# Strip-tiled scores in two small-head attentions of an eight-core Trainium2 vision tower

## Chip, cores and metric

One Trainium2 chip (trn2), all eight NeuronCores, one launch. The metric is device microseconds of the slowest core. Every core computes its own 8 of the 64 images with all the weights, and nothing is exchanged between cores.

## What is computed

The reference is a patch embedding followed by two layers. Only these parts matter here:

```python
h = embed(x)                                  # 64 images, 37 tokens each, D = 192
h = h + attention_0(layernorm(h))             # 12 heads of 64, causal softmax
h = h + ternary_ffn(layernorm(h))             # quantised, hidden 512
h = h + attention_1(layernorm(h))             # 12 heads of 16, rope, (erf(s)+1)*causal / sum
x = layernorm(h)
x = x + attention_2(layernorm(x))             # 12 heads of 16, softmax over all tokens
x = x + moe(layernorm(x))                     # 8 experts, top 2, hidden 768, gelu
out = h + x
```

The text calls attention_1 the second attention and attention_2 the third. In both a head has only 16 dimensions. For the second, each head takes a strip of 32 rows: the 16 rotated elements and their 16 swapped partners. For the third, the second 16 rows of each strip are zeros. So 12 heads make 3 groups of 128 rows with 4 heads in each.

## The kernel before

A core's 8 images of 37 tokens are 4 tiles of R = 74 tokens (two images each). Tiles 0 and 1 are half 0, tiles 2 and 3 are half 1. Projections are made for a half at a time, everything else for a tile. PSUM is one tensor `ps` of 8 banks. Tile i uses banks 2i and 2i+1 for its scores, so a half owns 4 banks.

The program is written engine by engine. Each engine runs its instructions strictly in the order of one string in `ORDER` (lines 50 to 82), a token naming a step and its tiles (`scores1.01` is step scores1 for tiles 0 and 1). Engines meet only at hand-written semaphores (`A1[...]` for the second attention, `A2[...]` for the third). No planner is involved: what stands behind a waiting instruction on its engine waits too.

Second attention, for one half:
- TensorE: `projections1` (K at L524/L525 through `project`, swapped K, Q, then V at L528/L529), `scores1` (L717), `weighted1` (L680), `outputs_turned` (L688), `outputs` (L695).
- VectorE: `queries_keys1` multiplies K and swapped K by the rope tables (L1296). It then writes the queries into `Qz1` (L1304): for each of the 4 heads of a group a copy of all 128 rows in which only that head's 32 rows are not zero (`rope_q` holds the table times a mask). GpSimd adds the two key parts (L439).
- `scores1(i)` then contracts all 128 rows: 4 matmuls per tile with the keys of a group as weights and 148 or 296 padded query columns moving.
- ScalarE: `erfs(i)` (L1019) reads a tile's two banks; VectorE: `weights1` (L1316) adds 1 and masks. `weighted1(i)` writes bank 2i.

Third attention, for one half:
- TensorE: `projections2` (Q, K, V), `scores2` (L738, one mask matmul of 444 columns per bank, and L741, 12 matmuls per tile, padded queries as weights and 74 key columns moving), `turned` (L600, 12 transposes per tile into the tile's own two score banks), `weighted` (L680).
- ScalarE: `keys_values2` makes the padded queries with 4 activations scaled by the head mask `quarter` (L1026), copies K (L1031), and `values_out` copies V (L1007). `exponentials` (L889) and `turned_out` (L894) work on half tiles.
- VectorE: `softmax_in` (L1172 and L1178): the peak of every head, then two subtractions, one per bank, each signalling `A2["less"]`.

Around these steps the orders are, on TensorE:

```text
turn3.0 hturn.2 turn3.1 hturn.3 proj1.1 down.23 scores1.01 turn3.23 proj1.3 weight1.01 scores1.23
oturn1.01 oproj1.01 weight1.23 oturn1.2 oproj1.2 oturn1.3
oproj1.3 turn5.01 proj2.1 turn5.23 scores2.0 proj2.3 scores2.12 turn2.0 scores2.3 turn2.12 weight2.01 oturn2.0
weight2.2 turn2.3 oproj2.0 oturn2.12 weight2.3 oproj2.1 oturn2.3 turn6.0 oproj2.23 turn6.1 logits.0 turn6.23
```

and on ScalarE `proj2_out.3 exp2.0 scores2.2 exp2.1 turn2_out.0 exp2.2 turn2_out.12 scores2.3 exp2.3`, where the step scores2 is the rounding of expert weights (L985, L988). On VectorE it is `y5.23 softmax2.0123 norm2.012`. The experts (L782 onwards) start when the router's logits are there. They are mostly TensorE.

Of the kernel before, what the change touches and what calls it, by code (L numbers as in the profile page):

```python
# [19 lines left out]
R = IPT * S  # L20
# [83 lines left out]
def build_program(nc, t):  # L104
    ctx = ExitStack()
    with ctx:
# [58 lines left out]
        rope_q = put(fix, "rope_q", [128, 4, R], F32)  # L165
        rope_k = put(fix, "rope_k", [128, 2, R], F32)
        allowed = put(fix, "allowed", [R, R], F32)
        quarter = put(fix, "quarter", [128, 4], F32)
# [63 lines left out]
        Qz1 = put(r, "Qz1", [128, T, NH, R], F32)  # L232
# [72 lines left out]

        def cols(i):
            return slice(i * R, (i + 1) * R)
# [13 lines left out]
        def _(sp):  # L321
# [12 lines left out]
            for n, dst in (("rope_q", rope_q), ("rope_k", rope_k), ("allowed", allowed), ("quarter", quarter), ("proj", proj)):  # L334
                sp.dma_start(dst[tuple(slice(None) for _ in dst.shape)], t[n]).then_inc(IN["rope"], 16)
# [162 lines left out]
        def _(pe):  # L498
# [95 lines left out]

            def turned(A, src, i):
# [81 lines left out]
            def weighted(A, ready, i):  # L677
                pe.wait_ge(A["pt"], ready * (i + 1))
                for n in range(NH):
                    mm = nc.tensor.matmul(ps[0:R, 2 * i, n * (HE + 1):(n + 1) * (HE + 1)],  # L680
                                          Pt1[:, i, n * R:(n + 1) * R], V1[:, i, n, :], start=True, stop=True)
                mm.then_inc(A["pv"], 1)
# [17 lines left out]
            def projections1(half):  # L700
                pe.wait_ge(*after(L3, "xt", 2 * half + 1))
                if half == 0:
                    pe.wait_ge(IN["w3"], 32)
                    pe.wait_ge(IN["rope"], 16 * 5)
# [5 lines left out]
            def scores1(i):  # L710

                pe.wait_ge(A1["qz"], 3 * (i // 2 + 1))
                pe.wait_ge(A1["kt"], i // 2 + 1)
                pe.wait_ge(A1["vo"], i // 2 + 1)
                for a, b in ((0, 4), (4, 6), (6, 8), (8, 12)):
                    at = a % 6 * R
                    mm = nc.tensor.matmul(ps[0:R, 2 * i + a // 6, at:at + (b - a) * R], KT1[:, a // 4, cols(i)],  # L717
                                          Qz1[:, i, a:b, :], start=True, stop=True)
# [14 lines left out]
            def scores2(i):  # L733
                pe.wait_ge(A2["qz"], 4 * (i // 2 + 1))
                pe.wait_ge(A2["kt"], i // 2 + 1)
                pe.wait_ge(A2["vo"], i // 2 + 1)
                for b in range(2):
                    nc.tensor.matmul(ps[0:R, 2 * i + b, 0:HR], query_rows[:, 1, :], key_cols[:, :], start=True, stop=False)  # L738
                    for m in range(6):
                        n = 6 * b + m  # L740
                        mm = nc.tensor.matmul(ps[0:R, 2 * i + b, m * R:(m + 1) * R], Qz1[:, i, n, :],  # L741
                                              KT1[:, n // 4, cols(i)], start=False, stop=(m == 5))
# [8 lines left out]
            def router_logits(i):  # L751
# [3 lines left out]
                for n, (k, wt) in enumerate(products(router_h, router_l, 0, E)):  # L755
# [6 lines left out]
                     "turn3": of_layer(turn_rows, L3), "proj1": odd(projections1), "scores1": scores1,  # L762
                     "weight1": weighted1, "oturn1": of_layer(outputs_turned, A1), "oproj1": of_layer(outputs, A1, 0),
                     "turn5": of_layer(turn_rows, L5), "proj2": odd(projections2), "scores2": scores2,
                     "turn2": of_layer(turned, A2, prob1), "weight2": of_layer(weighted, A2, 2),
# [74 lines left out]
        def _(act):  # L840
# [713 lines left out]
```

## Time and profile before

| | |
|---|---|
| runs of the kernel before | 262.76, 262.02, 262.26 us; median 262.26 |
| the profiled execution, its own time | 262.23 us |
| its span on the slowest core (core 6) | 260.4 us |
| spans of the eight cores | 256.8 to 260.4 us |
| TensorE busy in the span | 223.9 us (86%) |
| VectorE, ScalarE, GpSimd busy | 155.1, 125.9, 114.3 us |
| TensorE in the chain that ended last | 72% of the span |
| mean granted TensorE clock, core 6 | 0.893 |

The 1.8 us between the span and the run's time lie around the first and the last instruction. All times in the rows are microseconds from the start of core 6's span unless another core is named. A float32 matmul of this program shows up in the trace as two records of each kind, two weight loads (PEld) and two matmuls (PE). So x24 on a score line is 12 matmuls. Transposes of float32 data are one record each. In the windows, PEclk is the granted TensorE clock as a share of 2.4 GHz (0.50 is 1.2 GHz).

### The profile page before, as it was taken

What the parts mean: (1) busy time and instruction counts of PE and PEld (TensorE: products, weight loads), DVE (VectorE), ACT (ScalarE), POOL (GpSimd) and SP (SyncE); (2) the same over time, 40 slices, a digit from 0 to 9 for tenths busy, and PEclk for the clock granted to TensorE, in tenths of its full rate; (3) what the DMA queues carried; (4) which work ended last, traced back from release to release, by engine and by line L of the source; (5) the groups of instructions that cost most, each with busy time, mean ns of one, the idle gap of its engine ahead of it and who ended that gap; (6) DMA issues with size and microseconds to landing.
All of it is one profiled execution on the core that took longest, in us unless ns stands there. A gap on an engine that the chain in (4) does not pass through costs nothing.

```text
span 260.4 us, 4548 instructions; the slowest of 8 cores (256.8 to 260.4 us)
## 1 busy us (share of the span) xinstructions
PE 223.9 (86%) x1690; PEld 197.6 (76%) x1690; DVE 155.1 (60%) x369; ACT 125.9 (48%) x279; POOL 114.3 (44%) x157
## 2 busy tenths in 40 slices
PE   0967899899984669898889999949979999999994
PEld 0847758659961368696778999938979999999993
DVE  0043160129888845753964381596277899997574
ACT  1001137457159541913024992105766887685551
POOL 4175008050278621490540063161696888983000
PEclk9997799999999559999679995575879999999999
DMA  6999599500000000005000004100034442400001
GB/s 141 213 240 309 112 264 279 225 1 3 4 3 0 0 0 3 1 0 213 1 0 3 0 3 173 41 1 0 3 102 148 176 178 86 161 1 1 3 0 35
DMA packets 6677, 20.35 MB, mean 78 GB/s; under 512 B 1320, under 2 KB 3048, under 8 KB 6336
## 3 DMA queue, kind: packets, MB, share of 16 engines
q1 hardware_dynamic: 5840, 18.64, 22.8%
q0 software_dynamic: 384, 0.84, 2.0%
q10 hardware_dynamic: 432, 0.59, 0.9%
q8 instruction: 13, 0.21, 0.4%
q14 instruction: 8, 0.07, 0.1%
HBM read 19.84 MB, written 0.23 MB: 77 GB/s over the span
## 4 chain that ended last, share of the span: by engine, by line
PE 72%; DVE 11%; DMA 7%; ACT 3%; SPq 2%; issue 2%; POOL 1%; DVEq 0%; ACTq 0%; POOLq 0%
PE ps L782 13%; DMA w<-in_w_dram 7%; PE ps L524 6%; PE ps L680 6%; PE ps L525 5%; PE ps L791 3%; PE ps L528 3%; PE ps L529 3%; PE ps L796 3%; PE ps L792 3%; PE ps L795 3%; PE ps L793 3%; PE ps L612 3%; PE ps L741 2%; PE ps L717 2%; PE ps L600 2%
## 5 line engine op out<-in xcount | busy, mean ns | idle before, releaser
L1425 DVE TENSOR_TENSOR gl<-graw,gh 128x296 fp32r<-128x296 f32 x48 | 39.4, 821 | 9.6 <-ACT gh L1079 8.6
L447 POOL TENSOR_TENSOR e1l<-est,e1h 128x768 fp32r<-128x768 f32 x16 | 30.2, 1907 | 24.0 <-ACT e1h L985 23.9
L782 PE MATMUL ps<-xT,e1h 128*128 128x296 f32 x144 | 36.5, 318 | 0.0
L524 PE MATMUL ps<-xf,w 128*128 128x148 f32 x108 | 26.2, 328 | 4.2 <-DMA w<-in_w_dram 2.0
L1073 ACT ACTIVATE graw<-ps 128x296 f32<-128x296 f32 x48 | 20.1, 419 | 18.8 <-PE ps L782 18.7
L782 PE MATMUL ps<-xT,e1l 128*128 128x296 f32 x96 | 28.9, 311 | 0.0
L782 PEld LDWEIGHTS ps<-xT,e1h 128*128 128x128 f32 x144 | 26.7, 205 | 0.2 <-issue 0.2
L525 PE MATMUL ps<-xf,w 128*128 128x148 f32 x108 | 25.6, 324 | 0.0
L524 PEld LDWEIGHTS ps<-xf,w 128*128 128x128 f32 x108 | 20.0, 221 | 5.2 <-ACT xf L846 2.6
L379 POOL TENSOR_TENSOR vare<-mv,eps_ln 74x1 f32<-74x1 f32 x24 | 5.5, 229 | 40.6 <-DVE mv L1115 40.3
L1418 DVE TENSOR_TENSOR graw<-graw,ps 128x296 f32<-128x296 f32 x48 | 21.6, 452 | 2.7 <-PE ps L808 2.7
L1079 ACT CAST gh<-graw 128x296 fp32r<-128x296 f32 x48 | 20.9, 435 | 3.0 <-DVE graw L1418 2.1
L525 PEld LDWEIGHTS ps<-xf,w 128*128 128x128 f32 x108 | 20.0, 220 | 0.0
L782 PEld LDWEIGHTS ps<-xT,e1l 128*128 128x128 f32 x96 | 19.5, 203 | 0.0
L1172 DVE TENSOR_REDUCE peak<-ps 74x12 f32<-74x888 f32 x8 | 8.6, 1075 | 18.0 <-PE ps L575 9.9
L680 PEld LDWEIGHTS ps<-V,Pt 74*74 74x74 f32 x192 | 17.6, 184 | 2.0 <-DVE Pt L1316 1.9
L680 PE MATMUL ps<-V,Pt 74*74 74x17 f32 x192 | 17.8, 243 | 1.5 <-DVE Pt L1316 1.5
L397 POOL TENSOR_TENSOR V<-V,bv_t 74x768 f32<-74x768 f32 x4 | 6.7, 1679 | 26.1 <-ACT V L882 26.1
L453 POOL TENSOR_TENSOR e<-est,e 128x384 fp32r<-128x384 f32 x16 | 17.2, 1076 | 0.0
L791 PE MATMUL ps<-gh,e 128*128 128x296 f32 x48 | 15.6, 325 | 1.4 <-DVE gl L1425 1.4
L504 PE MATMUL ps<-wtok,xp 128*74 128x192 f32 x48 | 9.9, 376 | 6.4 <-DMA xp<-in_x_dram 6.4
L796 PE MATMUL ps<-gl,e 128*128 128x296 f32 x48 | 14.6, 304 | 0.0
(194 smaller groups left out, 533.9 us busy)
## 6 DMA issues: line engine op xcount, KB each, us to landing
est<-in_moe_dram SPq DMA_DIRECT2D x8, 768.0 KB, 4.7
est<-in_moe_dram SPq DMA_DIRECT2D x8, 576.0 KB, 5.7
w<-in_w_dram SPq DMA_DIRECT2D x1, 1152.0 KB, 10.4
win_in<-in_win_dram SPq DMA_DIRECT2D x1, 1024.0 KB, 7.8
w<-in_w_dram SPq DMA_DIRECT2D x5, 192.0 KB, 9.1
xp<-in_x_dram SPq DMA_DIRECT2D x3, 296.0 KB, 6.9
wtok<-in_wtok_dram ACTq DMA_DIRECT2D x3, 192.0 KB, 5.9
wo<-in_wo_dram SPq DMA_DIRECT2D x1, 576.0 KB, 17.6
```

The costliest lines, as they stand in the source:

```text
L447: nc.gpsimd.tensor_tensor(e1l[:, c, :], raw, e1h[:, c, :].bitcast(F32), ALU.subtract).then_inc(W["el"], 1)
L453: nc.gpsimd.tensor_tensor(e2[:, k, D + K1:2 * D], raw[:, :, 0:K0], e2[:, k, 0:K0].bitcast(F32), ALU.subtract).then_inc(W["el"], 1)
L524: nc.tensor.matmul(ps[:, bank, a:a + HALF], w[:, 0, c:c + 128], xf[:, 0, at], start=True, stop=False)
L525: return nc.tensor.matmul(ps[:, bank, a:a + HALF], w[:, 1, c:c + 128], xf[:, 1, at], start=False, stop=True)
L680: mm = nc.tensor.matmul(ps[0:R, 2 * i, n * (HE + 1):(n + 1) * (HE + 1)], Pt1[:, i, n * R:(n + 1) * R], V1[:, i, n, :], start=True, stop=True)
L782: mm = nc.tensor.matmul(ps[:, j % 4, 0:N], wt, xT[:, k, :], start=(n == 0), stop=(n == 4))
L791: nc.tensor.matmul(ps[:, 4, 0:N], w2[:, k, 0:K0], high, start=first, stop=False)
L796: mm = nc.tensor.matmul(ps[:, 5, 0:N], w2[:, k, K0:D + K1], low, start=False, stop=last)
L1073: nc.scalar.activation(graw[:, j % RING, :], ps[:, j % 4, 0:N], ACT.Gelu).then_inc(X["gelu"], 1)
L1079: nc.scalar.copy(gh[:, j % 3, :], graw[:, j % RING, :]).then_inc(X["gh"], 1)
L1418: nc.vector.tensor_tensor(graw[:, j % RING, :], graw[:, j % RING, :], ps[:, 6 + j // FM % 2, 0:N], ALU.mult).then_inc(X["gate"], 1)
L1425: nc.vector.tensor_tensor(gl[:, j % 3, :], graw[:, j % RING, :], gh[:, j % 3, :].bitcast(F32), ALU.subtract).then_inc(X["gl"], 1)
```

## The change

Queries are no longer zero-padded. `QT1` holds the 3 groups by token. A head's score is a matmul over its own 32 rows, weights and moving operand both taken from that strip. The four strips of the array write to four different banks: head 4c+strip of tile 2·half+s goes to bank 4·half+strip, columns (3s+c)·74. So the scores of the two tiles of a half share all four of the half's banks, and the scores are made for a half at a time. Steps that write over those banks, the transposes of the third attention and the weighted sum of the second, wait until both tiles have been read. The masks of the third attention stay full-height matmuls, one per bank. Order strings change for TensorE alone. Head order within `Pt1` changes, which `weighted` undoes (of the third attention too).

```diff
@@ order of TensorE
-        down.01 turn3.0 hturn.2 turn3.1 hturn.3 proj1.1 down.23 scores1.01 turn3.23 proj1.3 weight1.01 scores1.23
+        down.01 turn3.0 hturn.2 turn3.1 hturn.3 proj1.1 down.23 scores1.1 turn3.23 proj1.3 weight1.01 scores1.3
         oturn1.01 oproj1.01 weight1.23 oturn1.2 oproj1.2 oturn1.3
-        oproj1.3 turn5.01 proj2.1 turn5.23 scores2.0 proj2.3 scores2.12 turn2.0 scores2.3 turn2.12 weight2.01 oturn2.0
+        oproj1.3 turn5.01 proj2.1 turn5.23 scores2.1 proj2.3 turn2.0 scores2.3 turn2.12 weight2.01 oturn2.0
...
+        def strips(i):
+            return ps[0:R, 4 * (i // 2):4 * (i // 2) + 4, i % 2 * 3 * R:(i % 2 + 1) * 3 * R]
...
+            def turned2(i):
+                pe.wait_ge(A2["less"], 4 * (i // 2 + 1))
+                turned(A2, prob1, i)
...
+            def strip_products(half):
+                for s in range(2):
+                    for c in range(3):
+                        for strip in range(4):
+                            yield (4 * half + strip, (3 * s + c) * R, slice(2 * HE * strip, 2 * HE * (strip + 1)), c,
+                                   cols(2 * half + s))
+
+            def scores1(half):
+
+                pe.wait_ge(A1["qz"], half + 1)
+                pe.wait_ge(A1["kt"], half + 1)
+                pe.wait_ge(A1["vo"], half + 1)
+                for bank, a, rows, c, at in strip_products(half):
+                    mm = nc.tensor.matmul(ps[0:R, bank, a:a + R], KT1[rows, c, at], QT1[rows, c, at], start=True, stop=True)
                 mm.then_inc(A1["s"], 1)
 
             def weighted1(i):
                 if i == 0:
                     pe.wait_ge(A1["ones"], 1)
+                pe.wait_ge(A1["erf"], 2 * (i // 2 + 1))
                 weighted(A1, 1, i)
...
+            def scores2(half):
+                pe.wait_ge(A2["qz"], half + 1)
+                pe.wait_ge(A2["kt"], half + 1)
+                pe.wait_ge(A2["vo"], half + 1)
+                for strip in range(4):
+                    nc.tensor.matmul(ps[0:R, 4 * half + strip, 0:HR], query_rows[:, 1, :], key_cols[:, :], start=True, stop=False)
+                for bank, a, rows, c, at in strip_products(half):
+                    mm = nc.tensor.matmul(ps[0:R, bank, a:a + R], QT1[rows, c, at], KT1[rows, c, at], start=False,
+                                          stop=(a == 5 * R))
                 mm.then_inc(A2["s"], 1)
...
-                act.wait_ge(A1["s"], i + 1)
-                nc.scalar.activation(Pt1[:, i, :].rearrange("p (b q) -> p b q", b=2), ps[0:R, 2 * i:2 * i + 2, 0:HR],
+                act.wait_ge(A1["s"], i // 2 + 1)
+                nc.scalar.activation(Pt1[:, i, :].rearrange("p (b q) -> p b q", b=4), strips(i),
                                      ACT.Erf, scale=float(HE) ** -0.5).then_inc(A1["erf"], 1)
...
-                for n in range(4):
-                    nc.scalar.activation(
-                        Qz1[:, 2 * half:2 * half + 2, :, :].rearrange("p s (c n) r -> p s c n r", n=4)[:, :, :, n, :],
-                        ps[:, 4 * half, 0:3 * HALF].rearrange("p (c s r) -> p s c r", c=3, s=2), ACT.Identity,
-                        scale=quarter[:, n:n + 1]).then_inc(A2["qz"], 1)
+                nc.scalar.copy(QT1[:, :, half_cols(half)], ps[:, 4 * half, 0:3 * HALF].rearrange("p (c r) -> p c r", c=3)
+                               ).then_inc(A2["qz"], 1)
...
+            def softmax2(i):
+                dve.wait_ge(A2["s"], i // 2 + 1)
+                scores = strips(i).rearrange("p b (n r) -> p b n r", n=3)
...
+                if i >= 2:
+                    dve.wait_ge(A2["turn"], 2 * (i - 1))
+                for b in range(2):
+                    nc.vector.tensor_tensor(prob1[:, i % 2, b * HR:(b + 1) * HR].rearrange("p (b n r) -> p b n r", b=2, n=3),
+                                            scores[:, 2 * b:2 * b + 2, :, :],
+                                            peak[:, i, 6 * b:6 * b + 6].rearrange("p (b n) -> p b n", b=2).unsqueeze(3)
+                                            .to_broadcast([R, 2, 3, R]), ALU.subtract).then_inc(A2["less"], 1)
...
-                for g in range(3):
-                    nc.vector.tensor_tensor(Qz1[:, 2 * half:2 * half + 2, 4 * g:4 * g + 4, :],
-                                            ps[:, 4 * half, g * HALF:(g + 1) * HALF].rearrange("p (i r) -> p i r", i=2)
-                                            .unsqueeze(2).to_broadcast([128, 2, 4, R]),
-                                            rope_q[:, :, :].unsqueeze(1).to_broadcast([128, 2, 4, R]), ALU.mult
-                                            ).then_inc(A1["qz"], 1)
+                nc.vector.tensor_tensor(QT1[:, :, half_cols(half)].rearrange("p c (s r) -> p c s r", s=2),
+                                        ps[:, 4 * half, 0:3 * HALF].rearrange("p (c s r) -> p c s r", c=3, s=2),
+                                        rope_q[:, :].unsqueeze(1).unsqueeze(1).to_broadcast([128, 3, 2, R]), ALU.mult
+                                        ).then_inc(A1["qz"], 1)
```

Left out of the diff above: the input `quarter` and its transfer go (one of five transfers on the semaphore that `rope` counts), `rope_q` shrinks from 4 x 74 to 74 columns, and `weighted` indexes `Pt1` by 3·(n mod 4) + n div 4.

## Rows read from the trace of the kernel before

**Rows 1.** The page, granted clock in 40 equal slices of the span, in tenths.

```profile
PEclk9997799999999559999679995575879999999999
```

**Rows 2.** Windows of core 6: stretch, length, busy by engine, granted clock, DMA.

```profile
94.60:98.90 4.30, 4.27 (x17) 4.27 (x18) 0.62 (x1) 0.36 (x1) 0.00 (x0) 0.50 0.02 4
145.40:153.90 8.50, 8.50 (x117) 8.13 (x116) 5.62 (x8) 8.15 (x16) 3.62 (x2) 1.00 0.01 2
153.90:156.90 3.00, 3.00 (x49) 3.00 (x47) 1.53 (x4) 2.96 (x7) 1.46 (x2) 1.00 0.00 0
156.90:170.50 13.60, 13.60 (x91) 12.56 (x89) 5.96 (x22) 2.39 (x7) 3.06 (x7) 0.50 0.29 103
```

**Rows 3.** Chain that ended last, second attention: start, length, what, records.

```profile
101.55 2.15 DVE Qz L1304 x3
103.74 3.23 PE ps L717 x16
```

**Rows 4.** Timeline of ScalarE in the same stretch; in brackets its idle time before.

```profile
102.90 0.47 ACT L1007 COPY V<-ps 74x384 f32<-74x384 f32 x1 [7.94 <-PE ps L529]
...
104.44 1.28 ACT L1019 ACT_TABLE_LOAD   x1
105.73 0.91 ACT L1019 ACTIVATE Pt<-ps 74x888 f32<-74x888 f32 x1
...
107.81 0.45 ACT L846 COPY xf<-ps 128x148 f32<-128x148 f32 x2
```

**Rows 5.** Timeline of TensorE, scores of the first attention, two strips of 64 rows.

```profile
55.89 1.02 PE L575 MATMUL ps<-KT,QT 64*74 64x74 f32 x24
56.84 0.42 PE L571 MATMUL ps<-key_cols,query_rows 71*74 71x444 f32 x1
```

**Rows 6.** Chain again, third-attention scores of tile 0.

```profile
140.41 0.20 PE ps L738
140.61 0.80 PE ps L741 x12
```

**Rows 7.** Chain: projections at half and full clock, weighted sums and scores of half 1.

```profile
95.98 0.49 PE ps L524 x2
...
99.50 0.25 PE ps L524 x2
...
114.41 3.15 PE ps L680 x48
117.56 3.05 PE ps L717 x16
...
125.89 2.95 PE ps L680 x24
```

**Rows 8.** Timeline of ScalarE after the projections of the third attention's half 1.

```profile
145.82 0.48 ACT L1007 COPY V<-ps 74x384 f32<-74x384 f32 x1 [0.19 <-PE ps L529]
146.31 1.28 ACT L889 ACT_TABLE_LOAD   x1
147.60 1.04 ACT L889 ACTIVATE prob<-prob 74x444 f32<-74x444 f32 x2
```

**Rows 9.** Timeline of VectorE, softmax of the third attention, tiles 2 and 3.

```profile
150.00 1.07 DVE L1172 TENSOR_REDUCE peak<-ps 74x12 f32<-74x888 f32 x1
...
153.71 1.14 DVE L1178 TENSOR_TENSOR prob<-ps,peak 74x444 f32<-74x444 f32 x2
```

**Rows 10.** Chain: last V matmul, transposes and weighted sums of the third attention.

```profile
145.46 0.33 PE ps L529 x2
...
152.56 1.54 PE ps L600 x24
154.10 3.31 PE ps L680 x48
...
157.74 2.94 PE ps L680 x24
```

**Rows 11.** Windows of core 0, the third attention: the granted clock there.

```profile
133.00:156.00 23.00, 22.55 (x214) 21.69 (x214) 11.42 (x23) 14.45 (x28) 6.14 (x8) 0.88 0.01 1
```

More of the change, by code:

```diff
@@ L164, in build_program @@
         wq_out = put(fix, "wq_out", [128, 4, D], BF16)
-        rope_q = put(fix, "rope_q", [128, 4, R], F32)
+        rope_q = put(fix, "rope_q", [128, R], F32)
         rope_k = put(fix, "rope_k", [128, 2, R], F32)
         allowed = put(fix, "allowed", [R, R], F32)
-        quarter = put(fix, "quarter", [128, 4], F32)
         proj = put(fix, "proj", [128, 2, 2, D], F32)
@@ L333, in _ @@
             sp.dma_start(wo1[:, :, :], t["wo1"]).then_inc(IN["wo1"], 16)
-            for n, dst in (("rope_q", rope_q), ("rope_k", rope_k), ("allowed", allowed), ("quarter", quarter), ("proj", proj)):
+            for n, dst in (("rope_q", rope_q), ("rope_k", rope_k), ("allowed", allowed), ("proj", proj)):
                 sp.dma_start(dst[tuple(slice(None) for _ in dst.shape)], t[n]).then_inc(IN["rope"], 16)
@@ L679, in weighted @@
                 for n in range(NH):
+                    at = 3 * (n % 4) + n // 4
                     mm = nc.tensor.matmul(ps[0:R, 2 * i, n * (HE + 1):(n + 1) * (HE + 1)],
-                                          Pt1[:, i, n * R:(n + 1) * R], V1[:, i, n, :], start=True, stop=True)
+                                          Pt1[:, i, at * R:(at + 1) * R], V1[:, i, n, :], start=True, stop=True)
                 mm.then_inc(A["pv"], 1)
@@ L731, in projections2 @@
                 values(2, V4, half).then_inc(A2["v"], 1)
[L733 to L742, printed above, removed]
+            def scores2(half):
[7 more added lines that the diff above has]
+                                          stop=(a == 5 * R))
                 mm.then_inc(A2["s"], 1)
@@ L761, in _ @@
                      "rturn": rows_in, "up": up_tensor, "hturn": hidden_turned, "down": down_tensor,
-                     "turn3": of_layer(turn_rows, L3), "proj1": odd(projections1), "scores1": scores1,
+                     "turn3": of_layer(turn_rows, L3), "proj1": odd(projections1), "scores1": odd(scores1),
                      "weight1": weighted1, "oturn1": of_layer(outputs_turned, A1), "oproj1": of_layer(outputs, A1, 0),
-                     "turn5": of_layer(turn_rows, L5), "proj2": odd(projections2), "scores2": scores2,
-                     "turn2": of_layer(turned, A2, prob1), "weight2": of_layer(weighted, A2, 2),
+                     "turn5": of_layer(turn_rows, L5), "proj2": odd(projections2), "scores2": odd(scores2),
+                     "turn2": turned2, "weight2": of_layer(weighted, A2, 2),
                      "oturn2": of_layer(outputs_turned, A2), "oproj2": of_layer(outputs, A2, 1),
@@ L1181, in softmax_in @@
                                             ALU.subtract).then_inc(A["less"], 1)
+            def softmax2(i):
+                dve.wait_ge(A2["s"], i // 2 + 1)
+                scores = strips(i).rearrange("p b (n r) -> p b n r", n=3)
+                nc.vector.tensor_reduce(peak[:, i, :].rearrange("p (b n) -> p b n", b=4), scores, AX.X, ALU.max
+                                        ).then_inc(vector_own, own_v.one())
+                dve.wait_ge(vector_own, own_v.n)
+                if i >= 2:
[5 more added lines that the diff above has]
+                                            .to_broadcast([R, 2, 3, R]), ALU.subtract).then_inc(A2["less"], 1)
             def quant_mean():
@@ L1476, in constants @@
     row = np.arange(128)
-    e, part, head = row % HE, row // HE % 2, row // (2 * HE)
-    table = np.where(part[:, None] == 0, cos[e], sin[e])
-    mine = (head[:, None] == np.arange(4)).astype(f)
-    rope_q = table[:, None, :] * mine[:, :, None]
+    e, part = row % HE, row // HE % 2
+    rope_q = np.where(part[:, None] == 0, cos[e], sin[e])
     rope_k = np.stack([cos[e], sin[e]], axis=1)
@@ L1484, in constants @@
     select = np.repeat(np.eye(E, dtype=f)[:, :, None], 128, axis=2)
-    return {"rope_q": rope_q.astype(f), "rope_k": rope_k.astype(f), "allowed": allowed, "quarter": mine,
+    return {"rope_q": rope_q.astype(f), "rope_k": rope_k.astype(f), "allowed": allowed,
             "ranks": ranks, "ident": np.eye(128, dtype=f), "masks": masks, "select": select}
```

18 lines of the change are left out of this document (5 added, 13 removed).

## The prediction, made before the changed kernel had run

> **What bounds the kernel now.** I read the chain that ended last first: 72% of it is TensorE, so the end is set by what TensorE does or is kept from doing. The changed steps lie between 101 and 157 us. There the reader should look at two things, how long each piece of the chain is and at which clock it ran. The page's clock line [rows 1] is not flat: it reads 5 in slices 14 and 15, 6 and 7 in 20 and 21, and 5 in three of 25 to 28. The windows say it exactly. From 94.6 to 98.9 the clock was 0.50 although TensorE was busy all the time, from 145.4 to 156.9 it was 1.00, from 156.9 to 170.5 it was 0.50 [rows 2]. A float32 projection matmul (two records) took 0.49 us at 0.50 and 0.25 at 1.00, 24 records of a weighted sum 2.95 against 3.15 for 48 [rows 7]: half the clock costs double. The stretch before the fall at 156.9 was not idle: it was the weighted sums of two tiles, 17 moving columns each, back to back [rows 2, 10]. So being busy with small matmuls didn't hold the clock. I then read ScalarE and VectorE around the changed steps for what takes over when the scores get short.
>
> **The change, part by part** (core 6, against the profiled execution's 262.23 us, 0.03 below the median of 262.26).
>
> *The new scores of a half.* 24 matmuls, 48 records. With all 128 rows in use 12 records take 0.80 us, 67 ns each [rows 6]. One after the other 48 would take 3.2 us, as now. The nearest row for strips is the first attention's: 24 records on two strips of 64 rows and two banks were followed after 0.95 us by the next line [rows 5], which is 12 rounds of 67 ns and 0.15 us in which nothing starts. So two strips overlap fully. Four strips would make 12 rounds again, 0.95 us. If only neighbouring pairs overlap (both records of a matmul are on one strip) it is 1.75, and without overlap 3.35. I take 0.95, since the two-strip rows show full overlap. For four strips the Trainium skill (TensorE: Matmul & The Clock Gate, Measured speedup vs the span model) gives 3.07 times, for 512 columns; by that a half would take 1.04 plus the 0.15, and the sum would be 0.24 larger for each half on the path. The 0.15 at the end speaks against the change too, being paid at every half: by the rule that a change of tiling mode drains the engine (the Trainium skill, TensorEngine Tiling (Array Packing), Key Properties) it is what is to be expected, and the trace agrees with its 0.15.
>
> *A. Second attention, half 0.* The padded product of 2.15 us [rows 3] shrinks to a quarter of its columns, some 0.54. Scores then wait for the V copy (102.90 + 0.47) [rows 4] and not for VectorE: start 103.45 in place of 103.74, and end at 104.4. But erf of tile 0 stands behind a table load that ends at 105.72 [rows 4]. Erf of tile 1 follows directly, at 106.64 instead of 107.00. The column copies behind it, and projections of half 1, come **0.4 earlier**. The other 2 us of TensorE's gain become idle time.
>
> *B. The clock in that hole.* From 104.4 to about 107.9 TensorE has only four transposes. Before, scores filled it to 106.97 [rows 3]. I expect the clock to fall there, since it fell after the thin work of 153.9 to 156.9 [rows 2]. Price: dense projections had to run 4.3 us at half clock before it came back at 98.9 [rows 2], of which half, 2.1, is lost. Bounds 0 (holds) and +2.1; I take **+1.7**, as the fall will not fall together with the start of the projections.
>
> *C. Half 1.* TensorE bound: weighted sums 3.15, then scores 3.05 [rows 7]. 3.05 becomes 0.95: **−2.1**. The new wait for both tiles' erf ahead of `weight1.2` costs nothing: VectorE masks tile 2 while ScalarE takes erf of tile 3 (0.91, [rows 4]), and `weight1.2` needs the mask anyway; if the mask were shorter it would cost some tenths. The output transposes of tiles 0 and 1 stand behind the scores and gain with them.
>
> *D. The clock after it.* The dense 3.05 us are gone there too, and around are weighted sums. At present the clock falls between slices 20 and 21, at about 126 us [rows 1]. I expect one fall earlier, before `weight1.2`: its 24 records would take 2.95 in place of half of 3.15 [rows 7], +1.4. Bounds 0 and +1.4 plus something for the output products; I take **+1.0**.
>
> *E. Third attention, half 0.* The four query activations become one on ScalarE, but scores already wait for the V copy, not for queries: nothing gained. Scores of both tiles now 4 masks of 0.20 and 0.95 = 1.75, against 2.00 for tile 0 alone [rows 6], tile 1 coming later: **−0.25**.
>
> *F. The new wait.* Count from the end P of half 1's V projection, now 145.46 + 0.33 = 145.8 [rows 10]. Before, scores of three tiles filled the time to the first transposes and weighted sums began at 154.10, P + 8.3 [rows 10]. After: V copy to P + 0.5, table load 1.28, exp of tile 0 1.04 [rows 8], so P + 2.85. Transposes end at P + 3.3. Only then, by TensorE's order, come the scores of half 1: 1.75, and 0.2 until VectorE sees them, P + 5.25. Now `turn2.2` writes over banks that tile 3's scores share and waits for `less` of both tiles: two softmaxes of 1.07 + 1.14 [rows 9], P + 9.7. Transposes 0.77 (half of 1.54, [rows 10]), and weighted sums start at P + 10.45: **+2.15**. Behind `turn2.2` on TensorE stand the weighted sums of tiles 0 and 1, long ready. On ScalarE `turn2_out.2` waits too, and exp of tile 3 and the rounding of expert weights stand behind it; these are needed only at `turn2.3`, after 6 us of weighted sums, and by the experts, much later.
>
> *G. The clock there.* TensorE is nearly idle from P to P + 2.9 and from P + 6 to P + 9.7. The clock that now holds until 156.9 falls before `turn2.2`. Its transposes take 0.77 more, the 48 records of `weight2.01` 2 × 2.94 in place of 3.31 [rows 10], 2.6 more: **+3.35**. Bounds: 0, and +5.1 if scores of half 1 are slow as well (1.75 more). Later work is at half clock now already, to 170.5 [rows 2].
>
> Sum: −0.4 + 1.7 − 2.1 + 1.0 − 0.25 + 2.15 + 3.35 = +5.45, so 262.23 + 5.45 = 267.7 us. The experts behind it only move; where the clock rises in them may give or take 1.7. The transfer of `quarter` and the smaller table land long before they are used and cost nothing.
>
> **The rivals.**
> 1. *The clock stays as it is.* B, D and G are zero: −0.4 − 2.1 − 0.25 + 2.15 = −0.6, 261.6 us, faster. For it: the thin work of 153.9 to 156.9 itself still ran at 1.00 [rows 2]. Against: 13.6 us at half clock right after thin work [rows 2]. If one of the three falls only, it is already slower. Chance 0.10.
> 2. *Strips overlap in pairs only*, as both records of a float32 matmul use one strip. 0.8 more at C, E and in F: +7.85, 270.1 us. Chance 0.12. Against: the 24 records of [rows 5] began and ended without a half-filled round.
> 3. *The change doesn't do what it says*, strips run one after the other. A becomes +1.2 (erf waits for 24 matmuls), C +0.3, E and F 2.4 more each, B disappears: about +12, 274.4 us. Chance 0.03; [rows 5] speak against it.
> 4. *The clock is lost earlier and for longer*: scores of half 1 at half clock (+1.75), and the rise within the experts one stretch later (+1.7): +8.9, 271.1 us. For it: core 0's mean clock in the third attention was 0.88, where core 6's was 1.00 [rows 2, 11], so luck of core 6 can be lost. Chance 0.15.
>
> **How the numbers follow.** The forecast, all terms with their signs, 0.60. The range: B and D at zero and the tail's 1.7 give 263.3, rivals 2 and 4 end at 271.1. I take 264.0 to 271.1, which leaves rivals 1 and 3 and a little outside. A measurement of this kernel can tell 0.3%, 0.8 us, from no change. Faster: rival 1, most of it, 0.08. Within: its upper part, 0.03. Slower: the rest, 0.89. Slower's own likeliest range is the range given.
>
> **What would show it.** Right: score groups of 48 records in about 0.95 us; erf of tile 0 still at 105.7; a hole on TensorE to about 107.9 and a window of clock 0.50 in the projections behind it; `turn2.2` waiting for VectorE's subtraction of tile 3 for over 3 us; the first 48 weighted records of the third attention in nearly 6 us. Wrong: clock 1.00 from 134 to 157, or score groups of 1.75 or 3.35 us. The forecast falls if weighted sums of the third attention start less than 9 us behind the V projection, or if the clock rises in the third attention's second half.

## The result, and the profile after

The changed kernel took 269.62 us (median of 4 runs, 268.1 to 271.02), the kernel before 262.14 beside it (4 runs, 261.03 to 262.76). The ratio is 1.0296, 95% interval 1.0233 to 1.0359: 7.5 us slower, where 5.45 were forecast; 269.6 lies in the range. Some executions of every kernel are slower, mostly with the cores of one die at a lower clock: the ratios leave them out, and the medians don't, except where the number of executions stands beside one. The profiled execution took 268.1 us, the fastest of the four, against 262.23 of the one before. Its span is 266.3 us on core 5, the other cores' spans are 262.5 to 266.2 us, and their mean clocks 0.844 to 0.863 (before: 0.880 to 0.901).

The page's clock line of the changed kernel, 40 slices of 6.66 us, against [rows 1]:

```profile
PEclk9995999999999559977579855566699999999999
```

Before, the low digits of the third attention began with slice 25. Now they begin with slice 24 and go on for six slices (slice 23, with 8, has the fall in it).

The second attention of the changed kernel, timeline of TensorE on core 5 (start, length, what, records, in brackets the idle time before), against [rows 3]:

```profile
103.58 1.03 PE L730 MATMUL ps<-QT,KT 32*74 32x74 f32 x48
105.61 0.35 PE L516 MATMUL ps<-ident,y 74*128 74x74 f32 x2 [1.00 <-DVE y L1128]
106.52 0.35 PE L516 MATMUL ps<-ident,y 74*128 74x74 f32 x2 [0.55 <-DVE y L1128]
107.89 0.52 PE L526 MATMUL ps<-xf,w 128*128 128x148 f32 x2 [1.03 <-ACT xf L858]
...
113.83 3.82 PE L687 MATMUL ps<-V,Pt 74*74 74x17 f32 x48
```

And the chain of the same core around the table load, against [rows 4]:

```profile
102.96 0.47 ACT V L1019
103.43 0.94 ACT select L1049
...
104.50 1.28 ACT L1031
105.79 1.13 ACT Pt L1031 x2
...
107.39 0.46 ACT xf L858 x2
```

The 48 records of a half take 1.03 us in place of 3.23 for the 16 long ones of its two tiles. But erf, which reads them, starts at 105.79, where it started at 105.73 before: it waits for its table. The load stands on ScalarE behind the V copy and behind two roundings of tables for the router and the experts (L1049 and L1050), which were there before too and are needed only some 70 us later. Moving them away might shorten the hole; no run tried it. The projections of half 1 start 0.4 earlier, and TensorE has a hole of 3.3 us with four transposes in it.

Windows of core 5 (length, busy by engine with records, granted clock, DMA), against [rows 2]:

```profile
107.90:113.80 5.90, 5.90 (x44) 5.78 (x45) 2.76 (x4) 2.55 (x4) 5.15 (x4) 1.00 0.00 1
...
116.60:123.40 6.80, 6.67 (x75) 5.72 (x75) 2.85 (x8) 2.13 (x4) 0.14 (x1) 0.51 0.57 202
137.10:150.70 13.60, 10.61 (x121) 9.19 (x120) 4.35 (x6) 6.32 (x12) 0.31 (x1) 1.00 0.00 1
150.70:178.00 27.30, 24.38 (x206) 22.53 (x205) 10.57 (x29) 9.58 (x22) 7.74 (x10) 0.50 0.15 51
```

and one of core 1:

```profile
105.70:109.20 3.50, 3.50 (x17) 3.50 (x16) 0.62 (x1) 1.21 (x3) 3.00 (x2) 0.51 0.00 0
```

Core 1 ran 3.5 us of half 1's projections at half clock, with TensorE busy all through them; so did five more cores (3.4 to 7 us). Cores 3 and 5 kept the clock there and lost it at 116.6, in the weighted sums. In the third attention all eight lost it, at 150.4 to 154.4, and kept half clock for over 27 us. Before, it fell at 156.9 on cores 6 and 7, at 157.6 on core 4, and at about 160 on the others. To compare cores, the times of this paragraph (116.6 and later) and those of falls further down are shifted, so that each core's first score of the second attention is at 103.74, where core 6 had it before.

The third attention, timeline of TensorE on core 5, against [rows 6, 10]:

```profile
149.27 0.95 PE L606 MATMUL ps<-ident,prob 74*74 74x74 f32 x12 [2.54 <-ACT prob L901]
150.03 1.29 PE L751 MATMUL ps<-key_cols,query_rows 71*74 71x444 f32 x4
151.24 1.80 PE L753 MATMUL ps<-KT,QT 32*74 32x74 f32 x48
152.98 1.70 PE L606 MATMUL ps<-ident,prob 74*74 74x74 f32 x12
157.59 1.70 PE L606 MATMUL ps<-ident,prob 74*74 74x74 f32 x12 [2.92 <-DVE prob L1202]
159.09 6.19 PE L687 MATMUL ps<-V,Pt 74*74 74x17 f32 x48
```

and of VectorE, against [rows 9]:

```profile
153.12 1.08 DVE L1196 TENSOR_REDUCE peak<-ps 74x12 f32<-74x888 f32 x1 [6.41 <-PE ps L753]
154.23 1.14 DVE L1202 TENSOR_TENSOR prob<-ps,peak 74x444 f32<-74x444 f32 x2
155.29 1.07 DVE L1196 TENSOR_REDUCE peak<-ps 74x12 f32<-74x888 f32 x1
156.40 1.14 DVE L1202 TENSOR_TENSOR prob<-ps,peak 74x444 f32<-74x444 f32 x2
```

Read the brackets: TensorE idles 2.54 us for the first exp, VectorE 6.41 us for the scores of half 1, then TensorE 2.92 us for VectorE's last subtraction. The three engines take turns. The scores of half 1 ran at half clock (1.80 in place of 1.03), and so did 48 records of weighted sums (6.19 against 3.31).

**Where the time went.** Mean over the eight cores of the time between the first instructions of steps, in us, worked out from the timelines of each core. The last two columns are kernels of the section below.

| from, to | before | changed | filled | filled_weights |
|---|---|---|---|---|
| first scores, second attention, to `weight1.0` | 10.50 | 11.62 | 10.25 | 10.25 |
| to `proj2.1` | 19.89 | 19.17 | 18.62 | 18.47 |
| to `proj2.3` | 9.18 | 9.24 | 9.20 | 9.17 |
| to `weight2.0` | 12.69 | 16.79 | 15.19 | 10.73 |
| to `weight2.2` | 3.56 | 6.31 | 3.33 | 6.77 |
| to the first expert's L794 (L782 before) | 22.18 | 22.19 | 21.89 | 22.26 |
| to the end of the span | 79.60 | 78.89 | 79.03 | 78.11 |
| sum | 157.6 | 164.2 | 157.5 | 155.8 |

Of the 6.6 us, 6.85 lie between `proj2.3` and `weight2.2`. The first scores start 0.37 us behind the end of the V copy before and 0.15 behind it now (the wait for `Qz1` is gone), so that counted from the V copy it is 6.4 us. That is one execution of each, and by their own times the two are 5.9 apart; the runs give 7.5, with 6.1 to 9.4 in the interval. So about 1 us of the 7.5 is in no step of this table.

### The profile page after: what moved, and what is told of

It reads as the page before. It is cut to its first block, busy times and chain, and to the rows that moved or that the text cites. A ratio compares the mean times of both kernels' runs of the same rounds, so it can differ in the third digit from the quotient of the medians.

```text
span 266.3 us, 4668 instructions; the slowest of 8 cores (262.5 to 266.3 us)
## 1 busy us (share of the span) xinstructions
PE 223.3 (84%) x1754; PEld 196.4 (74%) x1754; DVE 152.5 (57%) x365; ACT 122.6 (46%) x273; POOL 115.1 (43%) x157
## 4 chain that ended last, share of the span: by engine, by line
PE 70%; DVE 12%; ACT 5%; DMA 5%; POOL 3%; issue 2%; ACTq 0%; DVEq 0%; POOLq 0%
PE ps L794 13%; PE ps L526 7%; PE ps L527 6%; PE ps L687 6%; DMA wtok<-in_wtok_dram 5%; PE ps L803 3%; PE ps L530 3%; PE ps L531 3%; PE ps L804 2%; PE ps L805 2%; PE ps L807 2%; PE ps L808 2%; PE ps L618 2%; PE ps L606 2%; PE ps L634 2%
## 5 line engine op out<-in xcount | busy, mean ns | idle before, releaser
L1446 DVE TENSOR_TENSOR gl<-graw,gh 128x296 fp32r<-128x296 f32 x48 | 40.0, 834 | 7.7 <-ACT gh L1088 7.1
L794 PE MATMUL ps<-xT,e1h 128*128 128x296 f32 x144 | 35.7, 311 | 0.0
L526 PE MATMUL ps<-xf,w 128*128 128x148 f32 x108 | 27.5, 342 | 2.0 <-ACT xf L858 1.8
L794 PE MATMUL ps<-xT,e1l 128*128 128x296 f32 x96 | 28.6, 310 | 0.0
L527 PE MATMUL ps<-xf,w 128*128 128x148 f32 x108 | 26.3, 330 | 0.0
L794 PEld LDWEIGHTS ps<-xT,e1h 128*128 128x128 f32 x144 | 25.9, 198 | 0.2 <-issue 0.2
L526 PEld LDWEIGHTS ps<-xf,w 128*128 128x128 f32 x108 | 20.9, 230 | 3.0 <-ACT xf L858 2.7
L527 PEld LDWEIGHTS ps<-xf,w 128*128 128x128 f32 x108 | 21.0, 230 | 0.0
L687 PEld LDWEIGHTS ps<-V,Pt 74*74 74x74 f32 x192 | 20.2, 205 | 0.6 <-issue 0.5
L687 PE MATMUL ps<-V,Pt 74*74 74x17 f32 x192 | 20.1, 257 | 0.4 <-DVE Pt L1337 0.4
L794 PEld LDWEIGHTS ps<-xT,e1l 128*128 128x128 f32 x96 | 18.9, 197 | 0.0
L516 PE MATMUL ps<-ident,y 74*128 74x74 f32 x32 | 5.9, 293 | 13.4 <-DVE y L1128 8.9
L516 PEld LDWEIGHTS ps<-ident,y 74*128 74x128 f32 x32 | 4.1, 178 | 15.3 <-DVE y L1128 6.2
```

Of the source, the lines that this page charges most:

```text
L516: tr = nc.tensor.transpose(ps[:, 2 * i, c * R:(c + 1) * R], y[:, i, a:a + 128], ident[0:R, 0:R])
L526: nc.tensor.matmul(ps[:, bank, a:a + HALF], w[:, 0, c:c + 128], xf[:, 0, at], start=True, stop=False)
L527: return nc.tensor.matmul(ps[:, bank, a:a + HALF], w[:, 1, c:c + 128], xf[:, 1, at], start=False, stop=True)
L794: mm = nc.tensor.matmul(ps[:, j % 4, 0:N], wt, xT[:, k, :], start=(n == 0), stop=(n == 4))
L1446: nc.vector.tensor_tensor(gl[:, j % 3, :], graw[:, j % RING, :], gh[:, j % 3, :].bitcast(F32), ALU.subtract).then_inc(X["gl"], 1)
```

## The experiments

The theory: the short scores leave holes on TensorE in which the granted clock falls, and in the third attention `turn2.2` now waits for tile 3's softmax. The rivals: the strips don't overlap, or the wait alone is the loss.

**Each attention alone.** In a1_only the third attention is as before (padded queries `Qz1`, its scores by tile), in a2_only the second.

```diff
 a1_only
-        oproj1.3 turn5.01 proj2.1 turn5.23 scores2.1 proj2.3 turn2.0 scores2.3 turn2.12 weight2.01 oturn2.0
+        oproj1.3 turn5.01 proj2.1 turn5.23 scores2.0 proj2.3 scores2.12 turn2.0 scores2.3 turn2.12 weight2.01 oturn2.0
...
-                    at = 3 * (n % 4) + n // 4
+                    at = 3 * (n % 4) + n // 4 if A is A1 else n
...
 a2_only
-        down.01 turn3.0 hturn.2 turn3.1 hturn.3 proj1.1 down.23 scores1.1 turn3.23 proj1.3 weight1.01 scores1.3
+        down.01 turn3.0 hturn.2 turn3.1 hturn.3 proj1.1 down.23 scores1.01 turn3.23 proj1.3 weight1.01 scores1.23
...
-                    at = 3 * (n % 4) + n // 4
+                    at = 3 * (n % 4) + n // 4 if A is A2 else n
...
```

> Strips in the second attention only; the third attention keeps its padded queries, its scores by tile and its order. Theory (the wait and the lost clock in the third attention cost the time): within 0.5% of the kernel before, 261 to 263.5 us, the 2.5 us won on the scores being lost again to one or two stretches at half clock in the second attention. Rival (the lost clock in the second attention carries through everything): 265 us or more. Rival (strips are worth their 2.5 us): below 260.

> Strips in the third attention only; the second keeps its padded queries. Theory: nearly all of the loss of the changed kernel, 266.5 to 270 us, first weighted sums of the third attention starting more than 11 us behind the last V projection. Rival (the loss comes from the clock lost in the second attention): under 264 us.

Measured: a1_only 263.18 us, ratio 1.0018 (0.9968 to 1.0067). a2_only 267.95 us, ratio 1.0184 (1.0128 to 1.0241). In a1_only six of eight cores again had half clock in half 1's projections, and what scores save there is about what this costs. In a2_only the clock fell at 150.1 to 154.3 on all cores, as with the whole change. Counted as in the table, from the first scores to the end, a2_only takes 163.6 us, 6.0 more than before, and a1_only 158.6, 1.0 more. So most of the loss is the third attention's.

**Do the strips overlap?** In serial_strips the loop over strips is the outermost, so that neighbouring matmuls use the same strip.

```diff
-                for s in range(2):
-                    for c in range(3):
-                        for strip in range(4):
+                for strip in range(4):
+                    for s in range(2):
+                        for c in range(3):
```

> The changed kernel with the loop over strips outermost, so that twelve neighbouring records are on the same strip and nothing overlaps. Theory (four strips overlap in the changed kernel): a group of 48 records takes 3.2 to 3.4 us at full clock in place of 1.0, and the kernel is 6 to 12 us slower than the changed one, 276 to 281. Rival (the engine reaches ahead far enough to overlap even so, or it did not overlap before): same time as the changed kernel.

Measured: 280.93 us, ratio 1.0678 (1.0618 to 1.0738). Timeline of TensorE, the score groups of the second attention's half 0 and of the third's half 1:

```profile
100.84 2.77 PE L730 MATMUL ps<-QT,KT 32*74 32x74 f32 x48
...
157.98 5.05 PE L753 MATMUL ps<-KT,QT 32*74 32x74 f32 x48
```

The same 48 records take 2.77 us one after the other and 1.03 with the strip innermost, 2.7 times as long (3.2 to 3.4 us were expected). The first of these groups ran at full clock, the second at half. So the overlap is real, and the change does what it says. The Trainium skill (TensorE: Matmul & The Clock Gate, Measured speedup vs the span model) has 3.07 for four strips of 512 columns; this trace, with 74 columns and the group's start and end in the time, stays a little below it.

**The wait alone.** In weights_first the weighted sums of tiles 0 and 1, which are ready, go ahead of the waiting `turn2.2`.

```diff
-        oproj1.3 turn5.01 proj2.1 turn5.23 scores2.1 proj2.3 turn2.0 scores2.3 turn2.12 weight2.01 oturn2.0
+        oproj1.3 turn5.01 proj2.1 turn5.23 scores2.1 proj2.3 turn2.0 scores2.3 turn2.1 weight2.01 turn2.2 oturn2.0
```

> The changed kernel with one token moved: weight2.01 ahead of turn2.2 in TensorE's order, so that ready work no longer stands behind the wait for tile 3's softmax. Theory: 2 to 4.5 us faster than the changed kernel (265 to 267.5), the wait of turn2.2 gone; the half clock stays, so it remains slower than before. Rival (it is all clock, the wait costs little): within 1 us of the changed kernel. Rival (it is all the wait): back at 262.

Measured: 266.44 us, ratio 1.0137 (1.0082 to 1.0193), 3.2 us faster than the changed kernel. Timeline of TensorE:

```profile
151.43 1.70 PE L606 MATMUL ps<-ident,prob 74*74 74x74 f32 x12
152.93 6.19 PE L687 MATMUL ps<-V,Pt 74*74 74x17 f32 x48
158.95 1.68 PE L606 MATMUL ps<-ident,prob 74*74 74x74 f32 x12
```

The wait is gone altogether (no bracket at 158.95), but the weighted sums still take 6.19 us. So the wait is one part of the loss. What the clock is worth, the next kernels show.

**The clock alone.** filled is the changed kernel with matmuls whose result nobody reads in the three holes: 20 behind the scores of half 0 in the second attention (`scores1.1`), 20 ahead of `turn2.0`, 32 ahead of `turn2.2`. filled_late has only the 52 of the third attention.

```diff
+            def filler(n):
+                for k in range(4 * n):
+                    nc.tensor.matmul(ps[96:112, k % 4, 448:512], ident[:, 0:16], ident[:, 0:64], start=True, stop=True)
...
-        down.01 turn3.0 hturn.2 turn3.1 hturn.3 proj1.1 down.23 scores1.1 turn3.23 proj1.3 weight1.01 scores1.3
+        down.01 turn3.0 hturn.2 turn3.1 hturn.3 proj1.1 down.23 scores1.1 fill.5 turn3.23 proj1.3 weight1.01 scores1.3
...
-        oproj1.3 turn5.01 proj2.1 turn5.23 scores2.1 proj2.3 turn2.0 scores2.3 turn2.12 weight2.01 oturn2.0
+        oproj1.3 turn5.01 proj2.1 turn5.23 scores2.1 proj2.3 fill.5 turn2.0 scores2.3 turn2.1 fill.8 turn2.2 weight2.01 oturn2.0
```

> The changed kernel with idle TensorE time filled: 20 small float32 matmuls (16 by 64, results unused, partitions 96 to 111) between scores1.1 and turn3.23, 20 between proj2.3 and turn2.0, 32 between turn2.1 and turn2.2, none of which anything waits for. Theory (the holes cost the clock and the clock costs the time): the windows of the second projection and of the scores of half 1 stay at 1.00 and the kernel gets 2.5 to 5 us faster than the changed one, 264.5 to 267, although it does more. Rival (the time is the wait alone, the clock is a bystander): no gain or slower by up to 1 us, 269 to 271.

> As filled, but only the fills of the third attention (20 ahead of turn2.0, 32 ahead of turn2.2); the hole ahead of the second projection stays open. Theory (each hole costs its own stretch at half clock): between the changed kernel and filled, 264 to 267, the second projection again at half clock on most cores, the scores of half 1 at full. Rival (the first hole sets the clock of all that follows): as slow as the changed kernel, 268 or more. Other rival (only the late holes matter): as fast as filled, 262.2 within 0.8.

Measured: filled 262.18 us, ratio 0.9981 (0.9948 to 1.0014): with 72 matmuls more than the changed kernel it is 7.4 us faster, which is more than expected. filled_late 263.41 us, ratio 1.0043 (1.0005 to 1.0080), a little below its forecast; the 1.2 us between the two are the projections of half 1, at half clock again on six cores of filled_late and on none of filled. Timeline of TensorE in filled:

```profile
145.84 2.41 PE L765 MATMUL ps<-ident 128*16 128x64 f32 x40
148.45 0.96 PE L606 MATMUL ps<-ident,prob 74*74 74x74 f32 x12 [0.20 <-ACT prob L905]
149.21 1.00 PE L751 MATMUL ps<-key_cols,query_rows 71*74 71x444 f32 x4
150.14 1.03 PE L753 MATMUL ps<-KT,QT 32*74 32x74 f32 x48
151.10 0.97 PE L606 MATMUL ps<-ident,prob 74*74 74x74 f32 x12
152.00 3.75 PE L765 MATMUL ps<-ident 128*16 128x64 f32 x64
155.72 0.97 PE L606 MATMUL ps<-ident,prob 74*74 74x74 f32 x12
156.52 3.32 PE L687 MATMUL ps<-V,Pt 74*74 74x17 f32 x48
```

Everything in it runs at full clock up to the first 48 records of weighted sums: 1.03, 0.97 and 3.32 us where the changed kernel shows 1.80, 1.70 and 6.19. The wait of `turn2.2` is still there, under the unused matmuls: VectorE's last subtraction ends at 155.66. So the 7.4 us are the clock's, with the order and the waits left as they were. This kernel is the prediction's rival 1 made true (forecast: 261.6 us). It also says why the change wins next to nothing even so: by the table it gains 1.5 us up to `proj2.3` (39.57 against 38.07), and 0.5 from `weight2.0` to the experts, and `weight2.0` stands 2.5 us further behind `proj2.3`.

**Both remedies.** filled_weights has the first two fills, and in the third hole the weighted sums in place of fill.

```diff
-        oproj1.3 turn5.01 proj2.1 turn5.23 scores2.1 proj2.3 fill.5 turn2.0 scores2.3 turn2.1 fill.8 turn2.2 weight2.01 oturn2.0
+        oproj1.3 turn5.01 proj2.1 turn5.23 scores2.1 proj2.3 fill.5 turn2.0 scores2.3 turn2.1 weight2.01 turn2.2 oturn2.0
```

> The changed kernel with the 20 unused matmuls behind the second attention's half-1 scores and the 20 ahead of `turn2.0`, as in filled; in the hole ahead of `turn2.2` stand not unused matmuls but the weighted sums of tiles 0 and 1, moved ahead of it as in weights_first. Reached as a sum of the two (a hole of 2.9 us filled with work that is due anyway, the clock held as in filled, 262.2): 259 to 261.5 us, better than both kernels. Rival, that weighted sums of 17 moving columns don't hold the clock as the unused 64-column matmuls did: the clock falls ahead of `turn2.2` or in it, and tiles 2 and 3 are weighted at half clock, 262 to 265 us. The trace tells them apart by the clock between 150 and 160 us and by when `weight2.2` starts.

(Its "half-1 scores" are `scores1.1`, those of half 0.)

Measured: 260.73 us, ratio 0.9941 (0.9914 to 0.9968): faster than both kernels, by 0.6% against the one before. Timeline of TensorE on core 7:

```profile
149.62 1.03 PE L753 MATMUL ps<-KT,QT 32*74 32x74 f32 x48
150.59 0.96 PE L606 MATMUL ps<-ident,prob 74*74 74x74 f32 x12
151.54 1.77 PE L687 MATMUL ps<-V,Pt 74*74 74x17 f32 x24
154.48 1.93 PE L687 MATMUL ps<-V,Pt 74*74 74x17 f32 x24 [1.17 <-ACT Pt L910]
156.25 1.68 PE L606 MATMUL ps<-ident,prob 74*74 74x74 f32 x12
...
158.54 3.22 PE L687 MATMUL ps<-V,Pt 74*74 74x17 f32 x24 [0.37 <-ACT Pt L910]
```

The time fits the sum, and the rival's mechanism is in it too: the clock fell in front of `turn2.2` (1.68 us), so the weighted sums of tiles 2 and 3 are at half clock. But the first 48 records had passed by then, nearly all at full clock, and in place of the 2.9 us for VectorE they waited 1.17 for ScalarE's copy of tile 1. weights_first is the same kernel without the two fills. There the clock fell at 150.2 to 153.6, in masks and strips of half 1; with the fills it fell at 156.4 to 157.7. So the fall ahead of the weighted sums came from the holes that the fills close, and `turn2.2`'s wait isn't needed for it.

**Order and clock in the second attention.** a1_early is a1_only with the scores of half 1 ahead of `weight1.01` and erf and masks moved to match, a1_early_filled the same with 20 unused matmuls behind the first scores, before_early the kernel before with the same order.

```diff
-        down.01 turn3.0 hturn.2 turn3.1 hturn.3 proj1.1 down.23 scores1.1 turn3.23 proj1.3 weight1.01 scores1.3
+        down.01 turn3.0 hturn.2 turn3.1 hturn.3 proj1.1 down.23 scores1.1 turn3.23 proj1.3 scores1.3 weight1.01
...
-        proj1_out.3 norm1.01 weigh1.2 res1.01 weigh1.3 x1.01 norm1.2 y5.01 norm1.3 res1.23 x1.23 y5.23 softmax2.0123
+        proj1_out.3 weigh1.2 norm1.0 weigh1.3 norm1.1 res1.01 x1.01 norm1.2 y5.01 norm1.3 res1.23 x1.23 y5.23 softmax2.0123
...
-        erf1.01 turn3_out.23 weight1.01 proj1_out.3 oturn1_out.01 erf1.23 oturn1_out.23 turn5_out.01 proj2_out.1 turn5_out.23 proj2_out.3 exp2.0 scores2.2 exp2.1
+        erf1.01 turn3_out.23 weight1.01 proj1_out.3 erf1.23 oturn1_out.01 oturn1_out.23 turn5_out.01 proj2_out.1 turn5_out.23 proj2_out.3 exp2.0 scores2.2 exp2.1
```

> Strips in the second attention only, and there scores1.3 ahead of weight1.01 on TensorE, erf1.23 ahead of the output copies on ScalarE, the masks of tiles 2 and 3 between the norms of 0 and 1 on VectorE. Theory (the strips' gain was real but stood in front of a chain erf, mask, weighted sum that TensorE's order made wait): weight1.3 starts 3 to 5 us earlier than in the kernel before, and the whole is 2 to 4.5 us faster than before, 257.5 to 260. Rival (the clock takes it back, since the dense scores no longer stand between two thin stretches): 261 to 263.

> a1_early with the 20 unused matmuls between scores1.1 and turn3.23. Theory (the hole ahead of the second projection costs a stretch at half clock on most cores): 1 to 2 us faster than a1_early, projections of half 1 at 1.00 on every core. Rival (the hole's clock loss is made up for later): same as a1_early within 0.5 us.

> The kernel before, padded queries in both attentions, with the same reordering of the second attention as a1_early. Theory: part of the gain comes from the order alone; scores take 3.05 us and wait for 2.15 us of padding, so weight1.2 starts about 2 us later than in a1_early: 0.5 to 3 us faster than before, 259.5 to 261.8, and 1 to 3 slower than a1_early. Rival (the order is all of it): equal to a1_early.

Measured: a1_early 263.87 us, ratio 1.0045 (1.0019 to 1.0071); a1_early_filled 262.76, 1.0025 (1.0000 to 1.0050), 1.1 us below a1_early; before_early 264.35, 1.0069 (1.0040 to 1.0098). The first and the last missed their forecasts of a gain, and before_early, forecast 1 to 3 us above a1_early, is within noise of it. In a1_early the stretch from `weight1.0` to `proj2.1` got shorter (17.83 us, mean of the cores, against 19.35 in a1_only), as the new order should make it, but the one ahead of it got longer by more (13.42 against 11.62, of which 0.96 are the moved scores). On six cores the clock was low at about 109 to 113, and on all eight it fell again at 119 or 120. In before_early the 3.05 us of scores that were moved make most of 4.15 us more ahead of `weight1.0`, and the stretch behind got only 2.40 shorter (17.49 against 19.89). That the clock takes back the rest is shown for the part that the unused matmuls brought back; for the remainder it is only argued.

**Fills everywhere.** held is filled with the weighted sums of filled_weights and fills of 4 to 16 between the steps of both attentions and in front of the router (`fill.n` is 4n matmuls, `late.n` the same in bank 6), before_held the kernel before with such fills. The order of held from `down.01` on:

```diff
+        down.01 turn3.0 hturn.2 turn3.1 hturn.3 proj1.1 down.23 scores1.1 fill.5 turn3.23 proj1.3 weight1.0 fill.1 weight1.1 scores1.3
+        oturn1.01 oproj1.01 weight1.2 fill.2 weight1.3 fill.3 oturn1.2 oproj1.2 fill.2 oturn1.3
+        oproj1.3 turn5.01 proj2.1 turn5.23 scores2.1 proj2.3 fill.5 turn2.0 scores2.3 turn2.1 weight2.0 fill.2 weight2.1 fill.1 turn2.2 oturn2.0
+        late.1 weight2.2 late.1 turn2.3 oproj2.0 oturn2.12 late.1 weight2.3 oproj2.1 oturn2.3 turn6.0 oproj2.23 turn6.1 logits.0
+        late.3 turn6.2 late.4 turn6.3 logits.123
```

> The changed kernel with weight2.01 ahead of turn2.2 and unused matmuls (16 by 64, four to a step) wherever TensorE waits or runs only weighted sums: the holes of filled, between and behind the weighted sums of the second attention, and through the third attention to the router. They put up to 2 us on the path. Theory (half clock is what the chain pays for): clock 1.00 from 99 us to the experts on most cores, projections of the third attention's half 0 in 4.6 us and its weighted sums in 1.6 a tile everywhere; 250 to 257 us, faster than both kernels. Rival (VectorE's chain of norms and masks bounds these stages whatever the clock): 259 to 262.

> The kernel before, padded queries and its own order, with the same kind of unused matmuls at the places that held shares with it (none ahead of turn3.2, which has no hole there, and one step of four between the weighted sums of the third attention). Theory (the clock is separate from the strips): 253 to 259 us, faster than the kernel before and within 3 us of held. Rival (a full clock does not help where scores already fill TensorE): within 1 us of the kernel before.

Measured: held 272.1 us (mean of two executions, 271.64 and 272.65), ratio 1.0373 (1.0289 to 1.0458); before_held 269.6 (median of three), ratio 1.0289 (1.0209 to 1.0369). Both far from their forecasts. The cores drift apart: in the execution of 272.65 us the spans of held go from 254.4 us at a mean clock of 0.933 (core 7) to 270.8 us at 0.878 (core 3). The profiled execution of before_held (269.59 us) shows what the slower cores pay. Windows of its core 0 and its core 1, and the timeline of TensorE on core 0:

```profile
122.90:143.40 20.50, 19.39 (x119) 17.13 (x117) 10.16 (x33) 3.29 (x8) 6.13 (x14) 0.50 0.00 1
122.90:143.40 20.50, 18.88 (x165) 17.14 (x163) 11.14 (x35) 4.55 (x13) 5.59 (x14) 0.84 0.00 1
127.53 2.74 PE L753 MATMUL ps<-ident 128*16 128x64 f32 x24
```

The clock fell on all eight cores at about 123 us, in spite of the fills between the weighted sums, and stayed at half for 6.8 us on core 1 and 20.5 on core 0. A record of a fill comes every 112 ns there, twice as long as in filled, and where a fill isn't hidden this is time of the path. Why some cores got the clock back early and others late stays open.

## Why the forecast was right in direction and short in size

**A, −0.4.** As forecast: erf at 105.79, the column copies at 107.39 in place of 107.81, projections of half 1 0.4 earlier.

**B, +1.7.** Right on five of eight cores, where `weight1.0` starts 1.67 us later than where the clock held (3.5 us at 0.51 on core 1). Core 0 lost 2.6 us; cores 3 and 5 lost nothing, the bound of zero. The page shows core 5, and there the fall came one step later: half 1's scores took 1.81 us, and the end of the weighted sums 0.5 more. So the window of 0.50 that the prediction named as a sign is missing on the core of the page.

**C, −2.1, and D, +1.0.** Together −1.1 forecast, −0.7 measured (second line of the table). That C was right by itself is seen where the clock holds: in filled, scores of half 1 take 0.96 us of the chain, and on five cores `weight1.3` starts 9.8 us behind `weight1.0` in place of 11.65. D's early fall came on all eight cores of the changed kernel, but mostly in the scores and output products of tiles 0 and 1; all of `weight1.2`, from which the price was taken, was at half clock on cores 4 and 6 alone. A to D come to +0.2 by the forecast. Measured: +1.12 − 0.72, less the 0.22 of the earlier anchor, +0.18.

**E, −0.25.** Measured +0.06, which has the clock's rise in it.

**F, +2.15.** Right as a mechanism, and in its place: `turn2.2` waits 2.92 us for L1202 (the sign asked for over 3). The weighted sums start at 159.29 by the chain, 12.5 us behind the last V product, where P + 10.45 was forecast with fast transposes. From `proj2.3` to `weight2.0` the forecast was F and the slower transposes of G, 2.92 together, and 4.10 was measured.

**G, +3.35, is the term that was too small.** It let the clock fall ahead of `turn2.2`, while the scores of half 1 still ran at full speed. The clock fell behind the hole in front of `turn2.0`, on every core 0.9 to 2.1 us after `turn2.0` had begun. The chain on core 5:

```profile
150.23 1.09 PE ps L751 x4
151.31 1.78 PE ps L753 x48
...
159.29 5.98 PE ps L687 x48
```

So masks and strips of half 1 took 1.09 + 1.78 us of the chain in place of 1.75. These 1.12 are most of what is missing on core 5. On cores 0, 2 and 7 the fall came only within the strips and cost less; over the eight cores masks and strips took 0.9 us more than in filled, of the 1.18 between 2.92 and 4.10. The prediction had this as the first half of rival 4 (+1.75, chance 0.15); with it, the forecast becomes 267.7 + 1.1 to 1.75, 268.8 to 269.4. The step that failed is the assumption that of the two holes in the third attention the later one decides: the clock fell behind the first, in which TensorE idled for 2.54 us. The weighted sums were as forecast (6.31 − 3.56 = +2.75, forecast 2.6). The rival's other half, a later rise in the experts, didn't happen: 22.18 and 22.19 us up to the first expert, 79.60 and 78.89 behind it. The argument for this rival was misread too: in [rows 11] core 0's 0.88 comes from the projections of half 0, at half clock up to 138.5; behind them core 0 kept the full clock until 159.0, longer than core 6. Taken together, the three clock terms B, D and G were 6.05 us in the forecast, and filling the holes gave back 7.4. That the total came within 2.1 us is in part luck: B was 0 on two cores and 2.6 on another, and D's cost fell mostly on other steps than the one that its price was taken from.

**The rivals.** No overlap, and overlap in pairs only, are out (serial_strips, and 1.03 us for 48 records). The price of no overlap, 274.4 us, was 6.5 too low: it had B disappear, and in serial_strips the clock fell in half 1's projections all the same. Rival 1 isn't what happened, but its sum was right: 261.6 forecast, 262.18 with fills in the holes. That the new wait cost something by itself is shown by weights_first, and that the clock cost more by filled. What decides which cores keep the clock behind the hole of the second attention is not settled: two did, six didn't, with the same instructions.

## What to carry over

Work taken off a busy TensorE isn't a gain if what it leaves is a hole: look up what the shortened step waits for and feeds on the other engines, and at which clock the dense work behind it would then run. Where tiles begin to share buffers, every step that writes over them waits for the later tile; put work that is ready ahead of that wait. A change that makes holes should be tried with cheap unused matmuls in them once, which separates the price of the clock from the price of the wait; but fills that aren't hidden are time of the path, and double that once the clock is lost (112 ns a record in place of 57).

## What was not expected of the hardware

- Four strips of 32 rows overlap fully even with 74 moving columns and two records per matmul: 48 records in 1.03 us, 2.77 if the strips follow each other.
- 72 unused matmuls made the changed kernel 7.4 us faster (269.62 to 262.18). In a hole a record of them comes every 57 ns at full clock (64 in 3.68 us of the chain).
- The eight cores run the same program and don't get the same clock: in one execution two kept 1.00 through the projections of half 1 while six fell to half for 3.4 to 7 us, and in one of before_held the half clock that began at about 123 us lasted from 6.8 to 20.5 us, by core.
